# Row maxima moved by DMA from the queries' partitions into the stack's row, with the queries of all tiles interleaved

## The edit

`turn`, its copy and `neg_max_t` go. Two DMAs per pair read `neg_max` on its 128 partitions, 8 elements (32 bytes) of each, and write the 1,024 elements of the stack's row. So that these fall in order, query number q of tile t stands in column 8q + t of the stack instead of 128t + q: the splits of the queries write with a step of 8 elements, `score_max` reads its weights with a step of 8, and `score_exp` its queries in runs of 4 elements of every 8. The sums come out interleaved and are put in order by the transposes' steps of 4; ScalarE's copy of the transposed sums now takes all 32 columns of a head and tile, not 17. The first pair's stack is loaded in whole rows after all four splits, where it was loaded in two halves, the first after two splits.

```diff
-        neg_max_t = sb("neg_max_t", [2 * TB, 2, P], F32R)
...
-            return [parts[:, 2 * (side == "K") + n, tgl * 512:(tgl + 1) * 512] for n in range(2)]
+            if side == "K":
+                return [parts[:, 2 + n, tgl * 512:(tgl + 1) * 512] for n in range(2)]
+            tiles = slice(4 * tgl, 4 * tgl + 4)
+            return [parts[:, n, :].rearrange("p (q t) -> p t q", t=TB)[:, tiles, :] for n in range(2)]
...
             def store_max(p):
-                sp.wait_ge(*finished(("turn", p, 0)))
+                sp.wait_ge(neg_ready, p + 1)
                 for h in range(2):
                     row = ROWS * h + KS
                     sp.dma_start(stack[row:row + 1, 2 * (p % SLOTS), :].bitcast(F32),
-                                 neg_max_t[TB * h:TB * h + TB, p % 2, :].bitcast(F32)).then_inc(max_row_in[p % 2], 16)
+                                 neg_max[:, p % 2, TB * h:TB * h + TB].bitcast(F32)).then_inc(max_row_in[p % 2], 16)
...
-            sp.wait_ge(full_split, 2)
-            for h in range(2):
-                load_head(sp, 0, h, HALVES[0])
             sp.wait_ge(full_split, 4)
-            load_head(sp, 0, 0, HALVES[1])
+            load_head(sp, 0, 0)
...
-                elif kind == "turn":
-                    _, p, _ = item
-                    pe.wait_ge(neg_ready, p + 1)
-                    nc.tensor.transpose(to[0:2 * TB, 0:P], neg_max[:, p % 2, :].bitcast(F32),
-                                        ident[:, :]).then_inc(dve_psum, 1)
...
-                        last = nc.tensor.transpose(to[:, t * P:(t + 1) * P], out_t[:, t * P:(t + 1) * P], ident[:, :])
+                        last = nc.tensor.transpose(to[:, t * P:(t + 1) * P],
+                                                   out_t[:, :].rearrange("r (q t) -> r t q", t=4)[:, t, :], ident[:, :])
...
                 nc.tensor.matmul(psum[:, bank["M", unit, side, h], :],
-                                 stack_side(p, h, KS, 0)[:, qc * P:(qc + 1) * P],
+                                 stack_side(p, h, KS, 0).rearrange("r (q t) -> r t q", t=TB)[:, qc, :],
                                  stack_side(p, h, KS, 1)[:, side * 512:(side + 1) * 512],
...
-                queries = stack_side(p, h, KS + 1, 0).rearrange("r (t e q) -> r e t q", e=2, q=P)
+                queries = stack_side(p, h, KS + 1, 0).rearrange("r (q e t) -> r e q t", e=2, t=TB // 2)
...
-                    sums = src.rearrange("p (t h w) -> p t h w", t=TB, h=2)
-                    nc.scalar.copy(sums_sb[which % 2], sums[:, :, :, 0:VW]).then_inc(act_done, 1)
+                    nc.scalar.copy(sums_sb[which % 2].rearrange("p (e t) h w -> p e t (h w)", e=2),
+                                   src.rearrange("p (t e n) -> p e t n", e=2, n=64)).then_inc(act_done, 1)
...
             def both_halves(p):
                 dve.wait_ge(smax_read, 4 * TB * (p + 1))
+                if p >= 2:
+                    dve.wait_ge(max_row_in[p % 2], 32 * (p // 2))
...
-                if kind == "turn":
-                    if which >= 2:
-                        dve.wait_ge(max_row_in[which % 2], 32 * (which // 2))
-                    nc.vector.tensor_copy(neg_max_t[:, which % 2, :], src[0:2 * TB, 0:P]).then_inc(dve_done, 1)
```

More of the change, by code:

```diff
@@ L47, in layer_program @@
     M_ORDER = (0, 1, 2, 3)
-    TURN_AT = 4
     SCALE = float(HD) ** -0.5
@@ L127, in layer_program @@
         xn2_of = (xn2_of_0, xn2_of_1)
-        sums_sb = [w[:, :, :].rearrange("p c d -> p (c d)")[:, 0:2 * TB * VW].rearrange("p (t h w) -> p t h w", t=TB, h=2)
+        sums_sb = [w[:, :, :].rearrange("p c d -> p (c d)").rearrange("p (t h w) -> p t h w", t=TB, h=2)
                    for w in (wq_sb, wk_sb)]
@@ L165, in layer_program @@
         out_stored = sem("out_stored")
-        PIECES = {"T": 1, "Q": 2, "K": 2, "V": 2, "turn": 1, "out": 1, "A": 1, "O": 2, "N": 1, "H": 1,
+        PIECES = {"T": 1, "Q": 2, "K": 2, "V": 2, "out": 1, "A": 1, "O": 2, "N": 1, "H": 1,
                   "Y": FC}
-        ON_VECTOR = ("turn", "O", "Y")
+        ON_VECTOR = ("O", "Y")
         def pieces(*items):
@@ L196, in layer_program @@
             spread(TB * (p + 1), 1, pieces(("out", p, 0)))
-        turned_in = {TB * (p + 1) - LEAD: ("turn", p, 0) for p in range(PAIRS)}
         early = (pieces(("Q", 1, 1), ("T", 2, 0), ("T", 2, 1)) + projections(2, 0) +
@@ L229, in layer_program @@
         HELD, FILL, BACK = 1e6, 0.4, 0.15
-        READ = {"M": 0.6, "E": 0.48, "turn": 0.3, "out": 0.8}
+        READ = {"M": 0.6, "E": 0.48, "out": 0.8}
         def in_halves(s):
@@ L257, in sequence @@
                     fill = [(2, 256), (4, 256)]
-                elif not side_work[s] and s not in turned_in:
+                elif not side_work[s]:
                     fill = [(4, 512)]
@@ L268, in sequence @@
                 line += [("Z", n) for at, n in fill if at == couple]
-                if couple == TURN_AT and s in turned_in:
-                    line.append("turn")
                 if maxima:
@@ L276, in sequence @@
             line += [("Z", n) for at, n in fill if at == 4]
-            if TURN_AT == 4 and s in turned_in:
-                line.append("turn")
             line.append("W")
@@ L327, in plan @@
                         clock["pe"] += 0.2 + 0.9 * token[1] / 512.0
-                    elif token == "turn":
-                        visit(turned_in[s] + (0,), 0.4, banks)
                     elif token == "W":
@@ L397, in part_tokens, with same_shape @@
             side, _, tgl = item
-            return [parts[:, 2 * (side == "K") + n, tgl * 512:(tgl + 1) * 512] for n in range(2)]
+            if side == "K":
+                return [parts[:, 2 + n, tgl * 512:(tgl + 1) * 512] for n in range(2)]
+            tiles = slice(4 * tgl, 4 * tgl + 4)
+            return [parts[:, n, :].rearrange("p (q t) -> p t q", t=TB)[:, tiles, :] for n in range(2)]
+        def same_shape(item, whole):
+            return whole.rearrange("p (t q) -> p t q", q=P) if item[0] == "Q" else whole
         def load_x(engine, tg):
@@ L402, in load_x, with load_head @@
             engine.dma_start(x_sb[:, tiles, :], x_tiles[:, tiles, :]).then_inc(x_in[tg], 16)
-        def load_head(engine, p, h, tokens=slice(0, S)):
+        def load_head(engine, p, h):
             b, c, head = pair_of(p)
@@ L409, in load_head @@
                 row = ROWS * h + t * HD
-                engine.dma_start(stack[row:row + HD, slot:slot + 2, tokens].bitcast(F32),
-                                 parts[p0:p0 + HD, q_part:3 + k_part:2 + k_part - q_part, tokens].bitcast(F32)
+                engine.dma_start(stack[row:row + HD, slot:slot + 2, :].bitcast(F32),
+                                 parts[p0:p0 + HD, q_part:3 + k_part:2 + k_part - q_part, :].bitcast(F32)
                                  ).then_inc(stack_in[p % SLOTS], 16)
@@ L426, in normalise2 @@
                                  rstd[:, t:t + 1], ALU.subtract, ALU.mult).then_inc(xhat2_ready, 1)
-        HALVES = (slice(0, S // 2), slice(S // 2, S))
         def loaded(p):
-            loads = 2 * len(TERMS) * 16
-            return stack_in[p % SLOTS], loads * (p // SLOTS + 1) + (loads if p % SLOTS == 0 else 0)
+            return stack_in[p % SLOTS], 2 * len(TERMS) * 16 * (p // SLOTS + 1)
         block = ctx.enter_context(nc.Block())
@@ L520, in split @@
                 high, low = part_tokens(item)
-                nc.gpsimd.tensor_copy(high, whole_result(item)).then_inc(full_high, 1)
+                whole = same_shape(item, whole_result(item))
+                nc.gpsimd.tensor_copy(high, whole).then_inc(full_high, 1)
                 pool.wait_ge(full_high, n + 1)
-                nc.gpsimd.tensor_tensor(low, whole_result(item), high, ALU.subtract).then_inc(full_split, 1)
+                nc.gpsimd.tensor_tensor(low, whole, high, ALU.subtract).then_inc(full_split, 1)
             def split_block(k):
@@ L812, in _ @@
                         zero_sums(1, token[1])
-                    elif token == "turn":
-                        side_piece(*turned_in[s], 0)
                     elif token == "W":
@@ L899, in _ @@
                     act.wait_ge(full_split, 4)
-                    load_head(act, 0, 1, HALVES[1])
+                    load_head(act, 0, 1)
                 if item == ("Q", 1, 0):
@@ L921, in _ @@
                 for token in sequence(s):
[L922 to L925, removed]
+                    if token[0] == "E":
                         exponentials(step, SCORE_ORDER[token[1]])
@@ L1005, in split @@
                 high, low = part_tokens(item)
-                nc.vector.tensor_copy(high, whole_result(item)).then_inc(full_high, 1)
+                whole = same_shape(item, whole_result(item))
+                nc.vector.tensor_copy(high, whole).then_inc(full_high, 1)
                 dve.wait_ge(full_high, n + 1)
-                nc.vector.tensor_tensor(low, whole_result(item), high, ALU.subtract).then_inc(full_split, 1)
```

(23 more changed lines are left out.)

## The computation

```python
xn = modulate(layernorm(x), t_emb @ wt_attn + bt_attn)
q, k, v = heads(xn @ wq + bq), heads(xn @ wk + bk), heads(xn @ wv + bv)
attn = softmax(q @ k.T / 4)            # (2, 16, 1024, 1024)
x = x + (merge(attn @ v) @ wo + bo)
xn = modulate(layernorm(x), t_emb @ wt_ffn + bt_ffn)
return x + (gelu(xn @ w1 + b1) @ w2 + b2)
```

## The kernel as it stood

| | |
|---|---|
| median of 3 runs | 509.13 us (508.78 to 510.15) |
| the profiled execution | 510.7 us, span 508.7 us |
| TensorE (PE) busy | 500.3 us (98%) |
| TensorE weight loads (PEld) busy | 258.6 us (51%) |
| VectorE (DVE) busy | 400.9 us (79%) |
| ScalarE (ACT) busy | 339.2 us (67%) |
| GpSimd (POOL) busy | 157.7 us (31%) |
| mean granted TensorE clock | 0.997 of full speed |
| DMA | 12559 packets, 21.97 MB |

### Profiler output for the unedited kernel

How to read it: one execution, slowest core, us unless ns; L and a number is a source line. 1 busy time by engine, 2 the same in 40 slices (tenths; PEclk the granted TensorE clock), 3 DMA queues, 4 the chain that set the end, 5 groups by cost and what they waited for, 6 DMA issues and landing times.

```text
span 508.7 us, 9199 instructions
## 1 busy us (share of the span) xinstructions
PE 500.3 (98%) x3520; PEld 258.6 (51%) x3520; DVE 400.9 (79%) x741; ACT 339.2 (67%) x631; POOL 157.7 (31%) x148
## 2 busy tenths in 40 slices
PE   7999999999999999999999999999999999999997
PEld 4565453334333343334334444343334289898987
DVE  7367789999999999999999899999980067566271
ACT  1443348888888888888886768989898851413040
POOL 3033810112022571020824908921120701930000
PEclk9999999999999999999999999999999999999999
DMA  8269100325135053152253505050000000101011
GB/s 269 61 95 134 43 1 2 38 28 63 21 45 63 3 64 48 18 62 26 41 89 141 62 2 63 2 64 1 2 2 1 1 1 1 43 1 41 1 42 43
DMA packets 12559, 21.97 MB, mean 43 GB/s; under 512 B 2274, under 2 KB 8964, under 8 KB 12036
## 3 DMA queue, kind: packets, MB, share of 16 engines
q1 hardware_dynamic: 11564, 20.14, 23.8%
q10 hardware_dynamic: 952, 1.25, 0.9%
HBM read 6.57 MB, written 2.10 MB: 17 GB/s over the span
## 4 chain that ended last, share of the span: by engine, by line
PE 94%; DMA 2%; DVE 1%; SPq 1%; ACT 1%; issue 1%; ACTq 0%
PE psum L780 25%; PE psum L752 23%; PE psum L744 18%; PE psum L764 10%; PE psum L666 6%; PE psum L711 3%; PE psum L677 3%; PE psum L690 2%; DVE neg_half L1032 1%; DMA full<-in_L_cond_bv 1%; PE psum L617 1%; PE psum L655 1%; PE psum L700 1%; PE psum L719 1%; DMA stack<-neg_max_t 1%; PE psum L684 1%
## 5 line engine op out<-in xcount | busy, mean ns | idle before, releaser
L1032 DVE TENSOR_REDUCE neg_half<-psum 128x1 f32<-128x512 f32 x512 | 316.0, 679 | 19.2 <-PE psum L752 17.3
L876 ACT ACTIVATE probs<-psum 128x512 f32<-128x512 f32 x512 | 272.7, 600 | 47.4 <-PE psum L764 46.8
L764 PE MATMUL psum<-stack 49*128 49x512 f32 x512 | 182.5, 450 | 0.1
L752 PE MATMUL psum<-stack 48*128 48x512 f32 x512 | 176.8, 443 | 0.7 <-DMA stack<-neg_max_t 0.7
L780 PE MATMUL psum<-probs,v_sb 128*17 128x256 f32 (+1 forms) x1496 | 146.6, 464 | 0.2 <-ACT probs L876 0.2
L752 PEld LDWEIGHTS psum<-stack 48*128 48x128 f32 x512 | 77.9, 185 | 116.3 <-DVE neg_half L1032 58.0
L764 PEld LDWEIGHTS psum<-stack 49*128 49x128 f32 x512 | 80.1, 184 | 15.2 <-ACT probs L876 12.4
L546 POOL TENSOR_TENSOR rsum<-wq_sb,minus_one 128x16 f32<-128x16 f32 x8 | 23.3, 2910 | 115.7 <-ACT wq_sb L864 115.7
L884 ACT ACTIVATE hid_full<-psum,cols 128x512 f32<-128x512 f32 x32 | 21.7, 689 | 51.5 <-PE psum L744 51.5
L780 PEld LDWEIGHTS psum<-probs,v_sb 128*17 128x17 f32 x1496 | 24.8, 95 | 57.4 <-issue 29.1
L744 PE MATMUL psum<-w_high,stack 128*128 128x256 f32 x256 | 47.0, 283 | 0.0
(11 more groups left out here) (89 smaller groups left out, 400.4 us busy)
## 6 DMA issues: line engine op xcount, KB each, us to landing
stack<-parts SPq DMA_DIRECT2D x90, 128.0 KB, 4.4
w_sb<-in_L_cond_w SPq DMA_DIRECT2D x2, 1024.0 KB, 8.9
out_dram<-x_sb SPq DMA_DIRECT2D x8, 256.0 KB, 2.2
x_sb<-in_x SPq DMA_DIRECT2D x3, 512.0 KB, 6.9
stack<-parts SPq DMA_DIRECT2D x9, 64.0 KB, 2.5
x_sb<-in_x ACTq DMA_DIRECT2D x1, 512.0 KB, 3.4
attn<-in_L_cond_wt_attn ACTq DMA_DIRECT2D x1, 512.0 KB, 6.2
attn<-in_L_cond_wt_ffn SPq DMA_DIRECT2D x1, 512.0 KB, 8.1
```

What stands on the lines that cost most here:

```text
L752: nc.tensor.matmul(psum[:, bank["M", unit, side, h], :], stack_side(p, h, KS, 0)[:, qc * P:(qc + 1) * P], stack_side(p, h, KS, 1)[:, side ...
L764: nc.tensor.matmul(psum[:, bank["E", step, j], :], stack_side(p, h, KS + 1, 1)[:, kc * P:(kc + 1) * P], queries[:, half, :, :], start=True ...
L876: nc.scalar.activation(probs[:, step % PROBS, j, :], psum[:, bank["E", step, j], :], ACT.Exp, scale=SCALE).then_inc(act_done, 1)
L1032: nc.vector.tensor_reduce(neg_half[:, p % 2, side, TB * h + qc:TB * h + qc + 1], psum[:, bank["M", unit, side, h], :], axis=AX_X, op=ALU.m ...
```

## Forecast, written ahead of the run

The prediction took VectorE to set the pace where both passes run, TensorE close behind. From 509.1 us it took 4.3 (VectorE copies) and 1 (TensorE), added 0.5 (first load): 504.3 us, range 499 to 514.

## Timing with the edit

Run time went up by 4.2%.

The changed kernel takes 530.17 us (median of 4 runs, 529.59 to 531.38) against 509.32 us for the kernel before in the same comparison: a ratio of 1.0416, with a 95% interval of 1.039 to 1.0442. It is slower by 21 us, where 504.3 us was forecast, in a range of 499 to 514 us. The profiled execution has a span of 527.6 us, at a granted clock of 1.00.

A forecast was written before the change was run, and what follows sets the result against it.

The forecast's parts named there:

- the weights' stepped reads: First pass's 512 weight loads, read with a step of 8 elements: no term in the sum, only a possible loss.
- The prediction's sum: Whole kernel: 509.1 - 4.3 - 1 + 0.5 = 504.3 us; faster by over 0.3% given 0.60.
- case against itself: First pass's 512 weight loads: each from 185 ns to twice that, half of 95 us hidden, about 550 us; chance below.
- a chance of 0.27: Whole kernel: chance of a loss by the stepped weight loads or by the finer DMA landing late.
- That VectorE sets the pace where both passes run, with TensorE close behind: Stretches with both score passes: VectorE busy 98.5 and 95.5 of 100 us, setting the pace; TensorE only just behind.
- 58.0 us of idle time: TensorE, ahead of the weight loads of the maxima: idle time ending on a VectorE reduction, read as VectorE leading.
- 4.3 us for the copies on VectorE: VectorE: 16 copies of 0.268 us removed, 4.3 us, all counted as on the engine that sets the pace.
- 1 us on TensorE: TensorE: 16 transposes of 0.277 us and 5.0 us of waiting removed, of which about 1 us was counted.
- 0.5 us at the start: Kernel's head: first pair's later load ends near when TensorE finishes its head work; 0.5 us added.
- The new DMA: Move of the maxima to the row: finer DMA paid for by maxima leaving some 1 to 3 us earlier per pair.
- the larger copy on ScalarE: Copy of the sums: falls on an engine with room, ScalarE 82 to 87 us busy of 100; no term.

## Review

### Why the prediction was wrong

**The step that failed: that the weights' stepped reads would most likely cost nothing.** The prediction's sum, 504.3 us, had no term for them; they stood only in its case against itself, as a doubling of each load, half hidden, giving about 550 us, inside a chance of 0.27. They are the main cause of the outcome, 530.17 us against 509.32. With the queries of all tiles interleaved, the first pass reads its 128 weight columns with a step of 8 elements, and each of its 512 loads takes 310 ns (median) where 128 neighbouring elements took 183. Put alone into the kernel before, the stepped read made it slower by 25.6 us (533.69 against 508.12 us). With the stepped read alone taken out of the changed kernel, that one took 505.32 us, less than the kernel before. The two agree, 25.6 and about 25 us, and nothing else is needed for the loss.

**The mechanism in that case against itself was right, its size was not.** Each load grew by 70%, not by 100%, and the added 512 x 0.127 = 65 us showed as 25 us, so that about 60% was hidden, not half. What is hidden can be read from the timeline: between two blocks of products with the values, TensorE runs a group of couples, each one matmul of the first pass and one of the second, and each such group is longer by 0.12 to 0.13 us whether it holds one couple or four. One load per group is exposed, the rest are covered. Thirteen groups per pair of heads make 1.6 us, and the time from one pair to the next grew from 19.9 us (changed kernel, weights side by side) to 21.4 or 21.5 us.

The Trainium skill, Advanced Engine Details and Errata, section SBUF Cachelines, states that an access pattern needs at least two hits on a 16-byte line to hide the memory's latency. The weight loads agree with it: in the mean 185 ns side by side, 192 with a step of 2 elements (two to a line), 307 with a step of 4 and 313 with a step of 8 (one to a line). The second pass's moving reads, four to a line, were not slowed (530.2 us with them side by side, 530.17 without), which agrees too. The prediction had named this rule and given a loss a chance of only 0.27, although none of its rows stood against it.

**That VectorE sets the pace where both passes run, with TensorE close behind: it was the other way round.** The prediction took it from VectorE's busy time, 98.5 of 100 us, and from 58.0 us of idle time that ended on a VectorE reduction. That idle time is the weight loads'; the matmuls themselves were busy for 99.3 of 100 us, and in the whole execution those of the first pass waited 0.7 us, once, for a DMA. In the kernel before, TensorE's blocks fill a pair's 20.1 us (8.5 us of products with the values, 11.6 of groups). And with the stepped reads alone put in, a pair took 21.7 us, the 1.6 us that the thirteen groups add in full: an engine with time to spare would have taken up a part. VectorE only lost ground, from 98.5 to 94.4 us of 100 in the changed kernel, and its wait for the first pass's matmuls went from 17.3 to 31.3 us.

**What the change removes: 4.3 us for the copies on VectorE and 1 us on TensorE, less 0.5 us at the start.** Without the stepped weights, everything else that was changed gave 0.5% (ratio 0.9953, interval 0.9933 to 0.9973), 2.4 us, where the sum had 4.8. So the direction was right, the total about twice too large, and by the traces it was put on the wrong engine. The time from one pair to the next fell by 0.2 us, from 20.1 to 19.9, and 0.2 us is what the transpose of the maxima filled on TensorE: a group of one couple takes 0.64 us with it and 0.43 without. The one wait of 0.7 us for the moved maxima is gone as well. Together they fit the 3.3 us by which the first pass became shorter. The copy of 0.268 us on VectorE can enter that sum only through this one wait. No run took away the transpose or the copy alone, so this split is read from the traces and not shown by an experiment. The later load of the first pair shows no delay: the first pass begins at 33.1 to 33.9 us in the profiles with the new layout, and at 35.1 to 37.8 in those with the old.

**The new DMA and the larger copy on ScalarE cost nothing that shows.** The moves of 32 bytes from each of 128 partitions landed in 2.0 us in the median, and in none of the three kernels with this DMA does the trace show an instruction that waited for it. With the second pass's queries alone read side by side again, the changed kernel took 530.2 us, against 530.17 with the interleaved order.

### What to carry to other kernels

A layout that makes a transfer contiguous makes some other read stepped: list every reader of the tile, and look first at the one that runs most often, here 512 weight loads against 32 transfers. As far as these runs go, a stationary operand (the weights) of 4-byte elements should keep at least two wanted elements in each 16 bytes; a moving operand in runs of 16 bytes was free here. When two engines are busy nearly all the time, busy shares don't tell which sets the pace: look at which one's blocks fill the beat without a gap, and whose matmuls, not only weight loads, wait. A change must not put work on that engine, and here each 0.12 us in a group came through in full.

### What the runs showed of the hardware that was not expected

The price of a stepped weight load is nearer to a threshold than to a slope: in the mean 185 ns plain, 192 at a step of 8 bytes, 307 at 16 bytes and 313 at 32. The transposes of the sums, whose weights are now read with a step of 4 elements, show it too. Before, and after:

```profile
L690 PEld LDWEIGHTS psum<-ident,out_t x64: 137/140/144, 98.5 to 408.2; 128*128 128x128 f32 x64
```

```profile
L676 PEld LDWEIGHTS psum<-ident,out_t x64: 195/211/223, 99.5 to 427.0; 128*128 128x128 f32 x64
```

These longer loads don't show in the time: the group that holds the four transposes takes 2.13 us in the kernel before and in the changed kernel with the first pass's weights read side by side.

Writes with a step of 8 elements cost as well. GpSimd splits the queries stepped and the keys plainly; two of the changed kernel's splits one after the other, the queries' first:

```profile
53.73 1.11 POOL L512 CAST parts<-full 128x512 fp32r<-128x512 f32 x1 [12.97 <-DMA stack<-parts]
54.93 1.53 POOL L514 TENSOR_TENSOR parts<-full,parts 128x512 fp32r<-128x512 f32 x1
56.40 0.61 POOL L512 CAST parts<-full 128x512 fp32r<-128x512 f32 x1
57.09 1.28 POOL L514 TENSOR_TENSOR parts<-full,parts 128x512 fp32r<-128x512 f32 x1
```

The cast takes 1.11 us instead of 0.61 and the subtraction 1.53 instead of 1.28; VectorE's went from 0.42 to 0.64 and from 0.69 to 1.10 us. GpSimd has room for it. VectorE's four splits lie in the head of the kernel, and what they cost there was not taken apart.

The head of the kernel differs between executions, by about as much as the change without its stepped weights is worth. The 13 executions of the kernel before beside the experiments fall into spans of 505.4 to 506.7 us with a mean granted clock of 0.999 or 1.0, and of 507.5 to 508.4 us with 0.996 or 0.997. The stretch from 10 to 15 us (the last three columns are the granted clock, the DMA share and GB/s), in the kernel before:

```profile
10.00:15.00 5.00, 3.86 (x14) 2.73 (x14) 3.25 (x19) 1.63 (x3) 0.00 (x0) 0.66 0.89 299
```

And in the changed kernel with its weights read side by side again:

```profile
10.00:15.00 5.00, 5.00 (x22) 3.04 (x22) 3.54 (x19) 1.63 (x3) 0.00 (x0) 1.00 0.85 295
```

In the first, TensorE was idle for 1.14 us for the landing of the parameter rows, and its granted clock, which has the levels 1.2 and 2.4 GHz, was 0.66 of full speed in the mean of the stretch; in the second it had no such wait and kept full speed. In the kernel before with weights read at steps of 2 and 4 elements, TensorE waited 1.99 us for the modulation's weights to land, and the granted clock was 0.63 from 10 to 15 us and 0.68 from 15 to 20. The kernel before with the reads at a step of 8 put in shows 0.66 in that stretch too. So the spans of the two profiled executions, 508.7 and 502.6 us, must not be subtracted for the worth of what else was changed; the runs' medians and the length of the first pass are what counts.
